# GRU step in a graph network kernel: order of low-weight matmuls, and the fp16 scan ahead of the fp32 scan in the first half

**Trace summary.** How to read it: one execution, slowest core, us unless ns; L and a number is a source line. 1 busy time by engine, 2 the same in 40 slices (tenths; PEclk the granted TensorE clock), 3 DMA queues, 4 the chain that set the end, 5 groups by cost and what they waited for, 6 DMA issues and landing times.

```text
span 5188.3 us, 344511 instructions
## 1 busy us (share of the span) xinstructions
PE 5058.1 (97%) x131794; PEld 4292.5 (83%) x131795; DVE 2952.8 (57%) x16350; ACT 2088.9 (40%) x15372; POOL 845.8 (16%) x5071
## 2 busy tenths in 40 slices
PE   7899999999999999999999999999999999999989
PEld 7765579999999999999999999999999545555554
DVE  6551346666666666666666666666666534445551
ACT  0111035555555555555555555555555101221110
POOL 0000012222222222222222222222222100000000
PEclk9999999999999999999999999999999998999989
DMA  1012200000000000000000000000000100011011
GB/s 60 0 73 80 92 27 0 0 0 0 0 0 0 0 0 0 0 0 0 0 0 0 0 0 0 0 0 0 0 0 0 58 17 6 29 35 36 19 50 43
DMA packets 28932, 81.11 MB, mean 16 GB/s; under 512 B 1594, under 2 KB 1834, under 8 KB 28858
## 3 DMA queue, kind: packets, MB, share of 16 engines
q1 hardware_dynamic: 28858, 80.03, 4.2%
HBM read 58.08 MB, written 21.95 MB: 15 GB/s over the span
## 4 chain that ended last, share of the span: by engine, by line
PE 95%; DVE 2%; issue 2%; DVEq 1%; ACT 0%; POOL 0%; DMA 0%; ACTq 0%; SPq 0%; POOLq 0%
PE psum L494 64%; PE psum L563 8%; PE psum L363 5%; PE psum L353 4%; PE psum L575 4%; PE psum L411 3%; PE psum L476 2%; PE psum L549 2%; PE psum L639 1%; DVE r L876 1%; PE psum L426 0%; PE psum L458 0%; DVEq L871 0%; DVE r L875 0%; DVE stat L809 0%
## 5 line engine op out<-in xcount | busy, mean ns | idle before, releaser
L494 PE MATMUL psum<-h,r 128*128 128x16 f16 (+1 forms) x80000 | 3049.3, 181 | 8.8 <-ACT psum L703 4.4
L494 PEld LDWEIGHTS psum<-h,r 128*128 128x128 f16 x80000 | 2545.7, 96 | 96.8 <-ACT psum L703 5.0
L494 PE MATMUL psum<-h,hn 128*128 128x16 f16 (+1 forms) x40000 | 1798.4, 177 | 0.0
L494 PEld LDWEIGHTS psum<-h,hn 128*128 128x128 f16 x40000 | 1417.0, 96 | 0.0
L994 DVE TENSOR_TENSOR_SCAN psum<-mul_rz,psum 128x6 f32<-128x6 f32 x5000 | 873.7, 175 | 596.5 <-PE psum L494 548.6
L703 ACT COPY psum<-big 128x2 f32 (+1 forms) x7506 | 1003.4, 163 | 0.0
L315 POOL TENSOR_TENSOR upd_add<-upd,signs 128x4 f32<-128x4 f32 x2500 | 503.4, 201 | 2690.1 <-DVE h L1011 1520.1
L716 ACT ACTIVATE mul_n<-psum 128x2 f32<-128x2 f32 x2500 | 435.0, 174 | 1184.1 <-DVE psum L994 1184.0
L1008 DVE TENSOR_TENSOR_SCAN upd<-upd_mul,upd_add 128x8 f32<-128x8 f32 x2500 | 437.8, 175 | 412.8 <-ACT upd_mul L721 300.1
L725 ACT ACTIVATE upd_add<-psum 128x2 f32<-128x2 f32 x2500 | 434.7, 174 | 251.3 <-DVE psum L1000 237.2
L1000 DVE TENSOR_TENSOR_SCAN psum<-mul_n,psum 128x8 f32<-128x8 f32 x2500 | 445.9, 178 | 112.0
(11 more groups left out here) (224 smaller groups left out, 2539.3 us busy)
## 6 DMA issues: line engine op xcount, KB each, us to landing
ws<-in_Wl SPq DMA_DIRECT2D x9, 1024.0 KB, 5.3
ws<-in_Wr SPq DMA_DIRECT2D x9, 1024.0 KB, 7.5
edge_counts<-adj SPq DMA_DIRECT2D x2, 3051.8 KB
edge_weights<-big SPq DMA_DIRECT2D x1, 6103.5 KB
adj_rows<-big SPq DMA_DIRECT2D x1, 6103.5 KB
adj<-adj_rows SPq DMA_DIRECT2D x1, 6103.5 KB
big<-edge_counts SPq DMA_DIRECT2D x1, 6103.5 KB
adj<-edge_weights SPq DMA_DIRECT2D x1, 6103.5 KB
```

Source lines behind the costliest of these rows:

```text
L494: m = mm(places, whh16[g][:, part, 2 * kc + k, (2 * c + j) * P:(2 * c + j + 1) * P], state.unsqueeze(1).broadcast_to([P, COPIES, 2 - part] ...
```

**Timings so far.**

| what | value |
|---|---|
| time, median of 3 runs | 5181.34 us (5180.46 to 5181.47) |
| time of the profiled execution | 5190.33 us |
| its span on the core | 5188.3 us |
| mean granted TensorE clock | 0.985 |
| busy: TensorE matmul, weight load | 5058.1 us (97%), 4292.5 us (83%) |
| busy: VectorE, ScalarE, GpSimd | 2952.8 us (57%), 2088.9 us (40%), 845.8 us (16%) |
| one GRU step in the timeline: first r scan of a step, of the next | 2599.86 us, 2602.53 us |
| state difference of half 0 (line 1017) in this step | 2601.05 to 2601.22 us |
| starts of eight weight loads in a row, from 2602.52 to 2602.73 | 0.21 us |
| chain that ended last, share of TensorE at line 494 (the GRU step) | 64% |

**Computes.**

```python
def gru(x_seq, W_ih, W_hh, b_ih, b_hh):          # x_seq 1250 x 512
    H = W_hh.shape[1]                            # 512
    pre_i = x_seq @ W_ih.T + b_ih
    def step(h, pi):
        ph = h @ W_hh.T + b_hh
        r = jax.nn.sigmoid(pi[:H] + ph[:H])
        z = jax.nn.sigmoid(pi[H:2 * H] + ph[H:2 * H])
        n = jnp.tanh(pi[2 * H:] + r * ph[2 * H:])
        h_new = (1.0 - z) * n + z * h
        return (h_new, h_new)
    h0 = jnp.zeros((H,), x_seq.dtype)
    _, ys = jax.lax.scan(step, h0, pre_i)
    return ys
...
h = gru(h, W_ih, W_hh, b_ih, b_hh)
return h @ W_fc + b_fc
```

**Patch.** In the first contraction half, the low-weight matmuls of all three gates of output half 0 come before all their high-weight matmuls; before, only those of r came first, and z and n followed with low and high in turn. In the second contraction half, the low-weight matmuls of r and n both come before the high-weight ones of r; before, only those of r. On VectorE the fp16 scan of half 0 now comes before the fp32 scan; in half 1 their order stays. The wait for GpSimd's store (`gru_kept`) stands ahead of the fp32 scan alone. The difference waits for the same two signals. The count of instructions that compute is the same.

```diff
                     pe.wait_ge(s("gru_state0"), 2 * t + 1)
                     pe.wait_ge(s("gru_put0"), t + 1)
-                    gru_gate(u, 0, 0, 0, part=1)
+                    for g in range(3):
+                        gru_gate(u, 0, 0, g, part=1)
                     pe.wait_ge(s("gru_state0"), 2 * t + 2)
-                    gru_gate(u, 0, 0, 0, part=0)
-                    for g in (1, 2):
-                        gru_gate(u, 0, 0, g)
+                    for g in range(3):
+                        gru_gate(u, 0, 0, g, part=0)
...
                     pe.wait_ge(s("gru_state1"), 2 * t + 1)
-                    gru_gate(u, 0, 1, 0, part=1)
+                    for g in (0, 2):
+                        gru_gate(u, 0, 1, g, part=1)
                     pe.wait_ge(s("gru_state1"), 2 * t + 2)
                     gru_gate(u, 0, 1, 0, part=0).then_inc(s("gru_r_mm0"), 1)
                     gru_gate(u, 0, 1, 1).then_inc(s("gru_z_mm0"), 1)
-                    gru_gate(u, 0, 1, 2).then_inc(s("gru_n_mm0"), 1)
+                    gru_gate(u, 0, 1, 2, part=0).then_inc(s("gru_n_mm0"), 1)
...
-            def update(t, u, c):
+            def arrived(t, c):

                 for gate in "nz" if c == 0 else "zn":
                     dve.wait_ge(s(f"gru_{gate}{c}"), t + 1)
-                dve.wait_ge(s(f"gru_kept{c}"), t + 1)
                 dve.wait_ge(s(f"gru_fresh{c}"), t + 1)
-                v.tensor_tensor_scan(upd[:, 1 - u, c], upd_mul[:, c], upd_add[:, c], 0.0, ALU.mult, ALU.add).then_inc(s(f"gru_upd{c}"), 1)
...
+            def update(t, u, c):
+                dve.wait_ge(s(f"gru_kept{c}"), t + 1)
+                v.tensor_tensor_scan(upd[:, 1 - u, c], upd_mul[:, c], upd_add[:, c], 0.0, ALU.mult, ALU.add).then_inc(s(f"gru_upd{c}"), 1)
+
             def low_part(t, u, c):

-                dve.wait_ge(s(f"gru_state{c}"), 2 * t + 3)
-                dve.wait_ge(s(f"gru_upd{c}"), t + 1)
+                for last in ("upd", "state") if c == 0 else ("state", "upd"):
+                    dve.wait_ge(s(f"gru_{last}{c}"), t + 1 if last == "upd" else 2 * t + 3)
...
                     scan_rz(t, 1, 0)
+                    arrived(t, 0)
+                    high_part(u, 0)
                     update(t, u, 0)
-                    high_part(u, 0)
                     low_part(t, u, 0)
                     scan_n(t, 1)
                     scan_rz(t, 1, 1)
+                    arrived(t, 1)
                     update(t, u, 1)
                     high_part(u, 1)
                     low_part(t, u, 1)
```

**Predicted.** It took a loop to set each step's period: ScalarE's copy, 68 matmuls (1.79 us), then scan, sigmoid, two copies and hand-over (about 0.86 us). 1250 steps x 0.015 = 19 us less gave 5162 us, range 5115 to 5200.

**After the run.** Change in run time: -0.34%.

The changed kernel takes 5167.27 us (median of 6 runs, 5162.0 to 5174.76), against 5181.16 us before on the same chip. The ratio is 0.9966, with a 95% interval of 0.9956 to 0.9976: 0.34% faster, or 13.9 us by the medians. The profiled execution took 5170.69 us, its span 5168.6 us, the granted clock 0.986 (0.985 before).

What follows compares the result with a forecast made beforehand.

Steps and rivals of the forecast that it cites:

- The wait for half 0's low state goes.: TensorE, first half: low state needed after twelve matmuls instead of four, about 0.015 us less a step, 19 us in all.
- The hole ahead of each step ends with ScalarE's copy, and the fp16 scan's place does nothing.: TensorE, before each step: ScalarE's second copy ends the 0.15 us hole; running the fp16 scan 0.09 us earlier doesn't shorten it.
- The page's row of the matmuls: Profile row of TensorE's GRU matmuls: a copy of line 703 ended 4.4 of 8.8 us idle, read as naming the releaser.
- The r gate of half 0 comes later by four matmuls (105 ns), and half of that is absorbed at the scan of n.: Half 0: r's last matmuls come 0.105 us later; some of the delay is absorbed where scan_n waits for r's sigmoid.
- The sum: Whole kernel: 1250 x 0.015 = 19 us less, giving 5162 us.
- The strongest way to the other side: Half 1: nothing absorbed, tanh delays sigmoid and copies, 0.015 us more a step, 5200 us; slower overall put at 0.24.

**Why the time came out near the forecast, and where the reasons were wrong.**

The main cause of the measured outcome, 0.34% faster, is the lead of the low-weight matmuls of z and n in the first contraction half. It covers the wait for half 0's low state. TensorE's loop body holds an even and an odd step. Before, TensorE needed that state after four matmuls and lost 15 ns in even and 24 ns in odd steps on it; now it needs it after twelve, and the wait is gone in every step. With this lead alone a step took 22 ns less in the trace (2657.9 for 2679.7), and the kernel took 5156.0 us against 5189.64 before, 0.61% less.

The other two parts of the change are the low-weight matmuls of n ahead in the second contraction half (the early n) and the fp16 scan ahead of the fp32 scan (the swap). Together they gave 7 of these 22 ns back: with all three a step took 2665.2 ns, and the kernel 0.34% less. The step times show this; the two ratios alone do not quite, as their intervals, 0.9922 to 0.9956 and 0.9956 to 0.9976, meet. One of the two without the other costs far more: the lead with the swap and without the early n made the kernel 0.58% slower than before, the lead with the early n and without the swap 0.39%, and the swap with neither the lead nor the early n 2.27%.

Point by point:

- **The wait for half 0's low state goes.** The mechanism was right, the size somewhat small. The forecast had 0.015 us a step, 19 us in all; the lead alone took 22 ns a step off, 27 us over 1250 steps. The starts of the weight loads show the wait: from the fourth to the sixth load 67 ns in even and 76 in odd steps, where 52 is the pace. From the fourth to the fifth alone it looks like more, 52 and 61 for 26, but the next load catches up 11 ns.
- **The hole ahead of each step ends with ScalarE's copy, and the fp16 scan's place does nothing.** The hole is the stretch without weight loads before the next step's first matmuls, which wait for the fp16 scan of half 0 and for a copy of ScalarE. The forecast's reading was wrong, and this was the step that carried most of the reasoning. TensorE has to pass two waits, and what follows the signal is not equally long for both. The wait for the fp16 scan, which makes the high part of the state, hangs on a register operation of TensorE, recorded as starting 38 ns after the scan's end and taking 32 ns; the first weight load follows 53 ns after that. The copy's wait hangs on that load itself and costs 51 ns after the copy's end, as the loads ahead of the changed kernel's odd steps show. Counted from the r scan, the fp16 scan ended at 1150 ns and the load started at 1273; the copy ended later, at 1205, but would have let it start at 1256. The scan bound by 17 ns. The page's row of the matmuls, which named the copy for 4.4 of 8.8 us of idle time, is no statement about 1250 holes of 0.15 us, 188 us in all. Two kernels show it. With the swap alone the hole ahead of an odd step went from 161 to 143 ns, and there the copy ends it. With all of the change but the swap it is 205 ns where the changed kernel has 143, and that kernel took 1.0039 of the time before.
- **The r gate of half 0 comes later by four matmuls (105 ns), and half of that is absorbed at the scan of n.** About right: the scan of n started 478 ns after the r scan before, held by n's matmuls, and 414 now, held by r's sigmoid. So 64 of the 105 ns come back. The other 41 ns are a loss, which the forecast's sum put at nothing. They delay the fp16 scan: with the lead and the early n but the old order of the scans, a step took 43 ns more than with the lead alone (2700.9 for 2657.9). With the swap, which puts that scan 91 ns earlier, they are covered. This is why the early n costs with the old order of the scans and pays with the new one.
- **Not seen: the swap delays the low state.** The difference that makes it started 288 ns after the first of the two scans and starts 382 ns after it now. In the changed order the wait for the fp32 scan comes first in the program, and the register operation that computes 2t + 3 for the second wait stands behind it, so that the semaphore releases the register operation (46 ns) and only then the difference. With the value computed at the start of the step instead, the difference again came 0.29 us after the first scan, and the step went from 2665 to 2649 ns in the trace. That this makes the kernel faster is not shown: its 8 runs lie in two groups, 5145.88 to 5153.7 and 5174.03 to 5186.75 us, their ratio (0.9936 to 0.998) overlaps the change's, and only a run of the faster group has a trace. The Trainium skill, page "Perfetto Trace Analysis", section "Identifying Dependency Chains", says that an instruction that waits for several engines may have EventSemaphore instructions ahead of it for the further waits. The trace agrees: before, such an instruction of 21 ns took the wait for the fp32 scan, and the difference itself waited for the fp16 scan and started 34 ns after its end.
- **Not seen: half 1 pays for it.** All of half 1 on VectorE runs behind that difference. TensorE now loses 14 ns in odd steps on half 1's high state, and with the lead and the swap but without the four early matmuls of n it lost 44 ns in even and 74 ns in odd steps on the low one (load 40 to 42: 96 and 126 ns for 52).
- **Not seen: the turn of TensorE's loop.** From the first register operation of the turn to the next step's first load the trace before has 569 or 570 ns in 622 of 623 turns (all but the first). No turn is shorter in the changed kernel, though the signals of the other engines come earlier there; it has 569 to 571 ns in 376 turns and 600 to 616 in 246. What makes the longer ones is open. Before the change the hole over the turn was 170 ns without the first one and the other one, held by the fp16 scan, 161, so the turn hardly showed. After it, the period from even to odd step fell by 28 ns and the one over the turn by less than 1 ns: what the second kind of step gained at one wait it lost at the turn and at half 1's high state.
- **The sum.** 5162 us was forecast and 5167.27 measured, 0.37% and 0.34% less. The closeness is partly luck: the gain of the lead was put at 19 us and is 27 by the step times, and the 9 us that the other two parts take back were not in the sum.

The strongest way to the other side that the forecast gave, half 1's sigmoid and the copies pushed back by a late tanh, did not occur: from the start of the last matmul of half 1's r gate to the start of the copy that signals, the trace has 641 ns before and 639 after on average.

**What to carry to other kernels.**

In a loop of small steps across engines, measure the distance between the starts of TensorE's weight loads at each point where a wait stands, over all steps, over two or three loads, rather than idle time or busy shares; the waits of 15 to 60 ns that decide such a kernel don't show otherwise. Of two signals that an instruction waits for, the later one isn't necessarily the one that holds it: add to each what still lies between the signal and the instruction, register operations above all. Keep the computation of a value that a wait compares with out of the stretch between the first wait that can block and the instruction, and time the parts of a combined change apart: here one of three took 22 ns off a step and all three together 15.

**What the runs showed of the hardware.**

- With TensorE's loop over ten steps, some 2000 instructions in its body, the kernel took 22% more time than before: instruction DMA went from 0.93 to 21.33 MB, with stops of 3.7 us at the turn and 2.3 us shortly after, and the mean granted clock was 0.902 for 0.986. The loop of two steps stops for 3.7 us at its first turn and at none of the others.
- The turn of the two-step loop on TensorE took no less than 569 ns from its first register operation to the next weight load in any kernel here, of which the compare-and-branch is recorded at 208 ns. Most of it runs beside earlier matmuls, and what is left over is a hole of 169 to 172 ns in the shorter turns between two loads, where the same two steps in a straight line have 142.
- A register operation between two waits cost VectorE 94 ns in each step, against a wait attached to the instruction itself, where the instruction starts about 34 ns after the signal's source ended.
